# Attention rounds and the start of the MLP: transposes at a round's end, first-layer tiles inside the last two rounds

### What is the reference?

```python
x = norm(x + conv_gate_block(x))      # layer 1
x = norm(x + routed_experts(x))       # layer 2, its result is "x2" below
# layer 3: attention with feature maps, 16 heads of 8, 32 features each
q, k, v = split(x @ Wqkv + bqkv)
f = lambda t: exp(t @ omega - 0.5 * sum(t * t))
den = f(q) @ sum_over_tokens(f(k))
num = f(q) @ (f(k).T @ v)
x = norm(x + (num / (den + 1e-6)) @ Wout + bout)          # "x3"
# layer 4: MLP, 128 -> 512 -> 512 -> 512 -> 128, ternary weights w, scales s
h = silu(x @ w1.T * s1) * (x @ w2.T * s2)
h = gelu(h @ h1.T * s3)
h = gelu(h @ h2.T * s4)
x = norm(x + h @ w3.T * s5)
```

### Which lines change?

The transposes of x2 stand last but for those of x3 in rounds 2 and up, on TensorE and ScalarE. On VectorE the values' bias comes ahead of x2's norm. Batch 7's queries are projected one round earlier, into bank 0, and their copies go to a room of their own. The branch is taken after round 6; within it, rounds 7 and 8 are written out with batch 0's four first-layer tiles between their steps, and batch 1's first tiles ahead of the output rows of batch 7. VectorE's and ScalarE's orders behind the rounds follow: batch 6's moments and norm and the copies and low parts of x3 of batches 5 to 7 come later.

```diff
@@ -278,7 +278,7 @@
         x2T = work[:, 1, SEQ:]
         rden, att = work[:, 2, SEQ:], work[:, 3, 0:SEQ]
         x2_hi, x2_lo = ([w[:, n, 0:SEQ] for n in range(2)] for w in (xT_hi, xT_lo))
-        st = room(x_in)[:, :, 0:SEQ]
+        st, st_last = room(x_in)[:, :, 0:SEQ], room(x_in)[:, :, SEQ:]
         exps_room = stage[:, starts[1]:starts[1] + HEAD_GROUPS * 2 * SEQ].rearrange("p (g c) -> p g c", c=2 * SEQ)
         qp = exps_room[:, :, 0:SEQ]
         kp = exps_room[:, :, SEQ:].rearrange("p g (t f) -> p g t f", t=TILES)
@@ -322,10 +322,17 @@
         def down_bank(u):
             return 7 if u in TWO_BANKS and u % 2 else 5
 
+        def query_parts(b, n):
+            return (st_last if b == BATCHES - 1 else st)[:, 2 + n, :]
+
         def qk_ps(b, part):
+            if isinstance(b, int) and b == BATCHES - 1 and part == 1:
+                return ps[:, 0, 0:SEQ]
             return ps[:, 7 if isinstance(b, int) and b == 0 and part == 0 else 1, (1 - part) * SEQ:(2 - part) * SEQ]
 
         def first_bank(i, m):
+            if isinstance(i, int) and i == 1 and m == 2:
+                return 0
             return opening_bank[m] if isinstance(i, int) and i == 0 else in_bank[m]
 
         def half_bank(bank, m):
@@ -643,8 +650,8 @@
             def attention_round(r):
                 own_values(r - 1)
                 x2_root(r + 3)
+                x3_root(r - 2)
                 low_x2(r + 2)
-                x3_root(r - 2)
                 answers_sum(r + 4)
                 x2_residual(r + 4)
 
@@ -699,16 +706,16 @@
                 answers_sum(6)
                 x2_residual(6)
                 x2_root(6)
+                x3_root(1)
                 low_x2(5)
-                x3_root(1)
                 answers_sum(7)
                 x2_residual(7)
 
             attention_first()
             for r in range(4, ROUNDS):
                 attention_round(r)
+            mlp_rest(1)
             x3_root(7)
-            mlp_rest(1)
             steps(pool, BATCHES, MLP_LAG, mlp_rest, ahead=1, first=EARLY)
 
 
@@ -849,12 +856,14 @@
 
                 if live(b, BATCHES):
                     act.wait_ge(at["qk"], 1 if b == 0 and part == 0 else query_count(b if part else b - 1))
-                    wait(act, at["qf"] if part else at["kf"], b)
+                    if part == 0 or b < BATCHES - 1:
+                        wait(act, at["qf"] if part else at["kf"], b)
                     w = 1 - part
+                    plain, squared = [query_parts(b, n) if part else st[:, n, :] for n in range(2)]
                     if b == 0:
                         act.wait_ge(wt["ff_lo"], FF_TILES)
-                    nc.scalar.activation(st[:, 2 * part, :], qk_ps(b, part), ACT.Identity, bias=qk_b[:, w:w + 1])
-                    nc.scalar.activation(st[:, 2 * part + 1, :], qk_ps(b, part), ACT.Square, bias=qk_b[:, w:w + 1]).then_inc(at["st"], 1)
+                    nc.scalar.activation(plain, qk_ps(b, part), ACT.Identity, bias=qk_b[:, w:w + 1])
+                    nc.scalar.activation(squared, qk_ps(b, part), ACT.Square, bias=qk_b[:, w:w + 1]).then_inc(at["st"], 1)
 
             def exps_of_round(r):
                 keys, queries = live(r, BATCHES), live(r - 1, BATCHES)
@@ -870,6 +879,7 @@
             def turned_x2(b):
                 if live(b, BATCHES):
                     act.wait_ge(at["tr"], b + 1)
+                    wait(act, at["tr3"], b - 4)
                     if b >= 2:
                         act.wait_ge(at["qk"], query_count(b - 2))
                     nc.scalar.activation(x2_hi[b % 2], ps[:, 0, 0:SEQ], ACT.Copy)
@@ -884,13 +894,17 @@
 
             def attention_round(r):
                 exps_of_round(r)
-                if r != 2:
+                if r < 2:
                     turned_x2(r + 2)
                 biased_and_squared(r + 1, 0)
-                biased_and_squared(r, 1)
-                if r == 2:
-                    turned_x2(4)
-                high_x3(r - 3)
+                if r < BATCHES - 1:
+                    biased_and_squared(r, 1)
+                if r == BATCHES - 2:
+                    biased_and_squared(BATCHES - 1, 1)
+                if r >= 2:
+                    turned_x2(r + 2)
+                if r < ROUNDS - 1:
+                    high_x3(r - 3)
 
             def mlp_first(i, tiles=range(FF_TILES)):
                 if isinstance(i, int) and i == 0:
@@ -945,17 +959,17 @@
                 attention_round(r)
             nc.scalar.activation(touched[:, :], ones[:, 0:1], ACT.Silu)
             mlp_first(0)
-            mlp_first(1, (0, 1))
-            high_x3(6)
-            mlp_first(1, (2,))
+            mlp_first(1, (0, 1, 2))
             second_gelu(0, range(FF_TILES))
+            high_x3(5)
             mlp_first(1, (3,))
             mlp_first(2)
+            high_x3(6)
             third_gelu(0, (0, 1))
             second_gelu(1, (0, 1))
-            high_x3(7)
             third_gelu(0, (2, 3))
             second_gelu(1, (2, 3))
+            high_x3(7)
             steps(act, BATCHES, MLP_LAG, mlp_step, first=MLP_LAG, left=3)
             third_gelu(6, (0, 1))
             second_gelu(7, (0, 1))
@@ -1558,14 +1572,13 @@
                 own_turned(r - 1)
                 inverse_sums(r - 2)
                 attended(r - 2)
+                biased_v(r + 1)
                 x2_norm(r + 2)
-                biased_v(r + 1)
                 low_x3(r - 4)
                 x3_norm(r - 3)
-                if r < ROUNDS:
-                    x3_residual(r - 2)
+                x3_residual(r - 2)
                 x2_moments(r + 3)
-                if r < ROUNDS:
+                if r < ROUNDS - 1:
                     x3_moments(r - 2)
 
             def mlp_first(i, tiles=range(FF_TILES)):
@@ -1685,27 +1698,33 @@
             x2_norm(4)
             x3_moments(0)
             x2_moments(5)
-            for r in range(3, ROUNDS + 1):
+            for r in range(3, ROUNDS):
                 attention_round(r)
             mlp_first(0, (0, 1))
-            x3_residual(7)
+            inverse_sums(7)
+            attended(7)
             mlp_first(0, (2, 3))
             parts_of_first(0)
-            mlp_first(1, (0, 1, 2))
-            x3_moments(7)
+            mlp_first(1, (0, 1))
+            x3_moments(6)
+            mlp_first(1, (2,))
+            x3_norm(6)
+            x3_residual(7)
             low_parts_of_second(0)
+            low_x3(5)
             high_parts_of_first(1, (0, 1, 2))
             mlp_first(1, (3,))
             high_parts_of_first(1, (3,))
             shared_low_parts(1)
+            x3_moments(7)
             mlp_first(2, (0, 1))
-            low_x3(6)
             x3_norm(7)
             mlp_first(2, (2, 3))
+            low_x3(6)
             low_parts_of_second(1, (0, 1))
-            low_x3(7)
             low_parts_of_second(1, (2, 3))
             high_parts_of_first(2)
+            low_x3(7)
             steps(dve, BATCHES, MLP_LAG, mlp_step, ahead=1, first=MLP_LAG)
 
 
@@ -2029,7 +2048,10 @@
             def keys_or_queries(b, part):
                 if live(b, BATCHES):
                     pe.wait_ge(at["lo"], b + 1)
-                    wait(pe, at["st"], min(2 * b + 1, 2 * BATCHES - 1) if part else key_count(b) - 1)
+                    if b == BATCHES - 1 and part == 1:
+                        pe.wait_ge(at["x3_lo"], BATCHES - 5)
+                    else:
+                        wait(pe, at["st"], 2 * b + 1 if part else key_count(b) - 1)
                     if b == 0:
                         pe.wait_ge(wt["att_lo"], 1)
                     w = 1 - part
@@ -2057,7 +2079,7 @@
                     pe.wait_ge(at["exps"], b + 1)
                     for n in range(2):
                         for g, rows in enumerate(group_rows):
-                            last = mm(query_ps[:, g, :], omega[rows, n, :], st[rows, 2 + n, :], start=n == 0, stop=n == 1)
+                            last = mm(query_ps[:, g, :], omega[rows, n, :], query_parts(b, n)[rows, :], start=n == 0, stop=n == 1)
                     last.then_inc(at["qf"], 1)
 
             def key_sums(b):
@@ -2107,7 +2129,11 @@
                 if live(b, BATCHES):
                     pe.wait_ge(at["x3"], b + 1)
                     wait(pe, at["x3_lo"], b)
-                    pe.wait_ge(at["x2T"], min(b + 6, BATCHES))
+                    pe.wait_ge(at["x2T"], min(b + 5, BATCHES))
+                    if b == BATCHES - 3:
+                        pe.wait_ge(ff["act"], FF_TILES + 3)
+                    if b >= BATCHES - 5:
+                        pe.wait_ge(at["st"], 2 * BATCHES)
                     for t in range(TILES):
                         last = transpose(ps[:, 0, SEQ + t * P:SEQ + (t + 1) * P], x_kept[:, b, t, :], ident)
                     last.then_inc(at["tr3"], 1)
@@ -2119,16 +2145,17 @@
                 keys_or_queries(r + 1, 0)
                 keys_or_queries(r, 1)
                 attention_rows(r - 2)
-                if r != 2:
```

(47 more changed lines are left out.)

### Where does the old version spend its time?

How to read it: one execution, slowest core, us unless ns; L and a number is a source line. 1 busy time by engine, 2 the same in 40 slices (tenths; PEclk the granted TensorE clock), 3 DMA queues, 4 the chain that set the end, 5 groups by cost and what they waited for, 6 DMA issues and landing times.

```text
span 329.0 us, 8920 instructions
## 1 busy us (share of the span) xinstructions
PE 302.7 (92%) x2917; PEld 276.7 (84%) x2917; DVE 247.2 (75%) x844; ACT 188.2 (57%) x394; POOL 165.5 (50%) x229
## 2 busy tenths in 40 slices
PE   7999999989898799999988999988889999999993
PEld 4888988978797699998977767765879999999993
DVE  2777988877886489689865699887986678766754
ACT  3144876663464356465466655663767676767333
POOL 0023577868767777986787666312022243324200
PEclk9999999999999999999999999999999999999999
DMA  7993011121127525222501300000000000000001
GB/s 214 405 413 110 16 35 34 34 57 41 51 63 189 181 85 193 62 74 76 152 24 35 124 2 2 2 3 2 4 0 0 19 0 16 16 16 0 19 18 37
DMA packets 17051, 23.22 MB, mean 71 GB/s; under 512 B 3440, under 2 KB 14448, under 8 KB 16224
## 3 DMA queue, kind: packets, MB, share of 16 engines
q1 hardware_dynamic: 14016, 17.84, 16.8%
q0 software_dynamic: 2272, 4.69, 4.2%
q10 hardware_dynamic: 720, 0.14, 0.2%
HBM read 16.93 MB, written 6.73 MB: 72 GB/s over the span
## 4 chain that ended last, share of the span: by engine, by line
PE 45%; DVE 15%; issue 7%; POOL 5%; ACT 4%; DMA 2%; POOLq 1%; SPq 0%; DVEq 0%; ACTq 0%
PE ps L2135 9%; PE ps L2136 9%; PE ps L1956 4%; PE ps L2199 3%; PE ps L1720 2%; PE ps L1722 2%; PE ps L1721 2%; PE ps L1942 2%; DMA routed<-sb_rows_of,sb_row 2%; ACT sb_stage L868 2%; PE ps L2051 2%; PE ps L2091 2%; PE ps L2073 2%; DVE sb_work L1527 2%; PE ps L2060 1%
## 5 line engine op out<-in xcount | busy, mean ns | idle before, releaser
L2135 PE MATMUL ps<-sb_w_hi,sb_fh_hi 128*128 128x256 f32 x256 | 61.1, 283 | 1.2 <-DVE sb_w_lo L984 0.6
L2136 PE MATMUL ps<-sb_w_lo,sb_fh_hi 128*128 128x256 f32 x256 | 59.8, 278 | 0.0
L2135 PEld LDWEIGHTS ps<-sb_w_hi,sb_fh_hi 128*128 128x128 f32 x256 | 48.2, 188 | 2.4 <-issue 1.1
L2136 PEld LDWEIGHTS ps<-sb_w_lo,sb_fh_hi 128*128 128x128 f32 x256 | 48.2, 188 | 0.0
L499 POOL DMA_INDIRECT routed<-sb_rows_of,sb_row x32 | 32.0, 1000 | 11.8 <-issue 8.7
L661 POOL TENSOR_TENSOR sb_w_lo<-sb_x_in,sb_w_hi 128x256 fp32r<-128x256 f32 x24 | 17.5, 756 | 34.7 <-DVE sb_w_hi L1650 34.7
L1956 PE MATMUL ps<-sb_w,sb_stage 128*128 x234 | 32.7, 276 | 0.0
L1956 PEld LDWEIGHTS ps<-sb_w,sb_stage 128*128 128x128 f32 x234 | 29.2, 192 | 0.1
L601 POOL DMA_INDIRECT answers<-sb_stage x24 | 24.0, 1001 | 9.4 <-ACT sb_stage L809 5.0
L1720 PE MATMUL ps<-sb_w_hi,sb_rT_hi 128*128 x78 | 28.4, 364 | 0.2 <-ACT sb_stage L803 0.2
L483 POOL TENSOR_TENSOR sb_veps_h<-sb_mv_h,sb_eps 128x2 f32<-128x2 f32 x16 | 5.0, 310 | 43.9 <-DVE sb_mv_h L997 38.4
(11 more groups left out here) (306 smaller groups left out, 922.8 us busy)
## 6 DMA issues: line engine op xcount, KB each, us to landing
sb_stage<-in_w SPq DMA_DIRECT2D x2, 1408.0 KB, 13.2
sb_stage<-routed SPq DMA_DIRECT2D x24, 65.0 KB, 1.8
sb_w<-in_w SPq DMA_DIRECT2D x1, 1536.0 KB, 17.9
sb_x_in<-in_x_tok SPq DMA_DIRECT2D x1, 1024.0 KB, 8.8
sb_x_in<-in_ff_h SPq DMA_DIRECT2D x1, 1024.0 KB, 6.1
sb_xT_in<-in_ff_h SPq DMA_DIRECT2D x1, 1024.0 KB, 4.9
sb_got_first<-answers SPq DMA_DIRECT2D x4, 256.0 KB, 3.0
sb_w<-answers SPq DMA_DIRECT2D x4, 256.0 KB, 3.8
```

The lines of the kernel that those rows point to most:

```text
L2135: mm(dst, w_hi, x_hi, start=start, stop=False)
L2136: last = mm(dst, w_hi, x_lo, start=False, stop=stop and exact)
```

### How long did it take before?

| | |
|---|---|
| median of 3 runs | 331.88 us (331.31 to 333.83) |
| the profiled execution | 330.81 us, span 329.0 us |
| TensorE matmul busy | 302.7 us (92%) |
| TensorE weight load busy | 276.7 us (84%) |
| VectorE busy | 247.2 us (75%) |
| ScalarE busy | 188.2 us (57%) |
| GpSimd busy | 165.5 us (50%) |
| granted clock of TensorE | 0.998 of full speed |

### What was predicted before the run?

TensorE was taken to bound the kernel nearly everywhere, with VectorE almost as full where the change acts. 0.7 - 0.3 + 0.6 made it 1.0 us faster, 330.9 us; range 328.2 to 332.7 us.

### Faster or slower?

Change in run time: +1.5%.

The changed kernel takes 337.29 us in the median (334.36 to 338.35) against 332.08 us for the kernel before, measured beside it (329.98 to 334.86). The ratio is 1.0147, with a 95% interval of 1.0107 to 1.0186: 1.5% slower, which is about 4.9 us. The forecast was 330.9 us. The ratios, here and in the experiments, leave out the executions that ran in the chip's slower state, and the medians of the experiments do not, so the two can differ by some tenths of a per cent.

The account below looks back on a forecast made before the run.

Parts of the forecast that it names:

- 0.4 us of it from the attention rounds: Attention rounds: 0.7 us gained from the new order, less 0.3 us given back by batch 7's query product.
- 0.6 us from the hand-over: Hand-over from attention to MLP: expected gain of 0 to 1 us, entered in the sum as 0.6 us.
- putting x2's transposes last and the values' bias ahead of x2's norm saves 0.7 us: Attention rounds: most of TensorE's 0.66 us idle time in the slice at 190 goes; counted as 0.7 us.
- batch 7's query product, pulled into round 6, costs 0.3 us: Pulled forward a round, the product gives back some 0.3 us, as that round leaves TensorE no room for it.
- the 0.90 us of waiting for the exponentials in round 7 stays: Last two rounds: the 0.90 us wait stays, as a first-layer tile goes in but the query product goes out.
- other tiles fill the waits of the round after: Last two rounds: tiles fill these waits, so batch 0's layer is complete about 2 us sooner.
- VectorE has the same list to work off: Hand-over: VectorE, nearly without pause from 228.61 to 241.97, starts batch 0's second-layer split within half a microsecond of 238.47.
- this head start: Last two rounds: batch 0's layer complete about 2 us sooner, a lead forecast to be lost to VectorE.
- the hand-over gains 0 to 1 us: Hand-over from attention to MLP: 0 to 1 us of gain, the rest of the lead being lost to VectorE.
- TensorE is full in the MLP proper: MLP proper: TensorE has no idle time, so what is saved by 250 is kept.
- The way to the slower side: Batch 7's moments and batch 6's later norm open new waits of 1.5 us: 332.4 us; over 1% slower given 0.06.

### Why was the prediction wrong?

The forecast was 1.0 us faster, 0.4 us of it from the attention rounds and 0.6 us from the hand-over from attention to MLP. The kernel became 1.5% slower, about 4.9 us. Measured in the traces, the time from the key sums of attention round 1 to the output layer of batch 0 (called the stretch below) grew from 72.00 to 76.64 us, 1.40 us of it in the rounds up to the key features of round 7 and 3.24 us behind them.

The main cause is the order of VectorE's queue in the hand-over. x3, the result of attention, is split into a high and a low part for the MLP. The changed kernel takes the low part of the last batch, batch 7, behind four casts for batch 2 (1.97 us), while TensorE's output layer of batch 0 waits for it: 1.93 us of idle time in which the forecast had TensorE full. With that one step put ahead of the casts, the kernel took 334.17 us against 331.19 us of before (ratio 1.0080 in place of 1.0147), and the stretch fell from 76.64 to 74.82 us. The second part is the same queue some 17 us earlier. With batch 6's moments of x3 (mean and variance for its norm) put back as well, into the last round, the ratio was 1.0045 and the stretch 73.09 us. These two steps of VectorE are 3.55 of the 4.64 us by which the stretch had grown. The forecast, step by step:

- That putting x2's transposes last and the values' bias ahead of x2's norm saves 0.7 us in the rounds: wrong. The profile of before showed 0.66 us of idle time there, and the forecast took all of it as gain. The new order alone, in the kernel before, gave a ratio of 1.0010 (0.9975 to 1.0045), and the rounds took 0.41 us longer. The transposes of x2 had stood between the output rows and the key sums, and so had also covered the time in which VectorE makes the residual of x3 that the query products need. Once they are moved, TensorE waits 0.70 us for the residual in the round where it had waited 0.66 us for the norm. The transposes had also been nearly free in their old place (0.59 us from output rows to key sums in round 5 with them, 0.55 us without) and add some 0.25 us in the new one.
- That batch 7's query product, pulled into round 6, costs 0.3 us: right in size for that round. Round 6 takes 7.52 us from key features to key features (210.33 to 217.85) against 6.53 us (212.50 to 219.03) with the new order of the rounds alone; of these 0.99 us, 0.66 are the gap at the branch and 0.33 are left for the product. But round 7 is rid of it, so that it is not a loss over both.
- The branch was not in the forecast. The changed kernel idles 0.66 us behind it with no semaphore to wait for. The branch taken early by itself cost nothing (ratio 0.9982, the rounds 36.52 us against 36.51). In the changed kernel, batch 3's transposes of x3 right ahead of it also wait for ScalarE's last query copies, which end at 216.64 us. With these transposes moved behind the branch the gap was gone, and the stretch shrank by 0.59 us. The Trainium skill ("Perfetto Trace Analysis", section "Sequencer Loop") says that an engine instruction is pushed into a queue and waits for its semaphores, while a control instruction starts executing in the sequencer's microcode. By that alone the branch could be taken while the transposes still wait; the trace shows 0.66 us of idle time all the same. That the sequencer itself stood at the late wait would explain it, but no run shows this directly.
- That the 0.90 us of waiting for the exponentials in round 7 stays, and that other tiles fill the waits of the round after: near enough. The wait is 0.78 us, and batch 0's first layer is complete 11.9 us behind round 7's key features, against 13.7 us before.
- That VectorE has the same list to work off, so that this head start is lost and the split of batch 0's second layer starts within half a microsecond of before: right from round 7 on. The first low part of that split starts 21.16 us behind round 7's key features in both kernels (217.31 to 238.47 before, 217.85 to 239.01 after). Counted from round 1's key sums it is 1.40 us later, which is the loss of the rounds. The cause is as forecast too: batch 6's moments and the wait for their root (0.71 us on VectorE) enter the list. TensorE, which now arrives earlier, waits 1.94 us in place of 0.32; that wait alone is not a loss, but it is head start not used. With the moments back it is 0.34 us, and the stretch is 1.73 us shorter.
- That the hand-over gains 0 to 1 us and that TensorE is full in the MLP proper, so that what is saved by 250 us is kept: this is the step that failed most. The hand-over lost 3.24 us. I followed VectorE's queue to batch 2's products and stopped, because TensorE was full there in the old trace. The change had moved one more step, from between two splits to the end of the queue's list, and the output layer starts only when all eight low parts are written. In the old kernel the last of them was done 1.27 us early, so the wait didn't show. At the second half of batch 0's third layer the changed kernel was 2.31 us behind (66.75 us from round 1's key sums before, 69.06 after). From there to the output layer it lost the other 2.33 us: the wait of 1.93 us, and batch 7's transposes, which had stood ahead of this mark before. The Trainium skill ("PSUM — Partial Sum Buffer", section "PSUM bank collisions raise a hardware error") asks for semaphores by bank and quadrant and not by address. This kernel keeps to it, and the trace shows what that can cost: batch 7's transposes lie in the other half of the bank that the output layer writes, and the output layer waits until VectorE has read them.
- The way to the slower side that the forecast named, new waits of 1.5 us from batch 7's moments and batch 6's later norm, was of the right kind, and its time, 332.4 us, was too small. It laid the 1.5 us on top of the forecast and so still kept the 0.6 us of gain from the hand-over. TensorE waits 0.44 us in place of 0.18 behind batch 7's moments. The output layer's wait and the branch's were not among the waits it named, and a chance of 0.06 for slower was far too low for a change that reorders four queues.

What stays open: with three of the steps undone (batch 7's low part early, batch 6's moments back, batch 3's transposes behind the branch) the stretch is still 0.50 us longer than before. The order of the rounds alone gave 0.25 us. In that kernel TensorE still waits 1.23 us ahead of batch 2's first layer (0.91 before the change), 0.43 us ahead of its last tile (0.18) and 0.65 us ahead of the second half of batch 0's third layer (0.34), against less waiting in the last two rounds. Which of the other steps of VectorE and ScalarE is behind these waits wasn't tried.

### What carries over to other kernels?

When a change delays a step on an engine that isn't the bottleneck, look up every wait on its semaphore, however far behind, and ask when each would be satisfied now; the profile of before shows no idle time for a wait that comes early. Work that fills one wait may have covered a second one behind it, so ask what stands there once it is gone. A head start on the bottleneck is worth only what the other engine's queue lets through: put what it needs first in that queue, and leave the rest in the holes that it had before.

### What did the runs show of the hardware?

- A branch on TensorE left no idle time behind transposes that didn't have to wait (0.37 us from the start of two transposes to the next matmul, as without a branch), and 0.66 us of idle time behind transposes that had waited for ScalarE.
- Much of the difference between executions arose ahead of the attention rounds: the start of round 1's key sums varied by 3.36 us between seven traces, while the 36.5 or 37.9 us that follow were alike within 0.1 us in kernels with the same order. So a distance between two marks in one trace resolved 0.5 us, where 12 timed runs with an interval of 0.4% each way didn't.
